# Attention and a mixture-of-experts feed-forward in one block, the tail of the first beside the start of the second

## The edit

Both parts are now written into one block, so each engine goes from attention into the feed-forward by its own program, with semaphores in place of the block's end. The buffers of both parts share memory as before, and are put in another order, so that those of the feed-forward that are written first lie on those of attention that are read last. The first pair is turned between the two last weighings, and its chunks begin behind `router_turn(8)`. What followed attention in turn is spread over the first pair's chunks by `late_beside`. The exponential is taken behind chunk 0 of the second pair. The 12 steps of the routing move from pair 0 and 1 to pair 1 and the start of pair 2, the count from the end of pair 0 to behind chunk 3 of pair 1, and the last `sort` from chunk 1 to chunk 2 of pair 3. The staging loads of the first expert's weights wait for the row maxima.

```diff
+            bank = ps_out[:] if t > ROUTED_IN_TURN and t % 2 else ps_max[:, 0]
...
-            act.wait_ge(weighted, KV * B)
-            act.wait_ge(job_done["out_b1"], B - 1)
-            nc.scalar.activation(out_t[:, 1, 2:4, :], ps_out[:], ACT.Copy).then_inc(out_copied, 1)
-            for st in range(ST):
+            def last_out():
+                act.wait_ge(weighted, KV * B)
+                act.wait_ge(job_done["out_b1"], B - 1)
+                nc.scalar.activation(out_t[:, 1, 2:4, :], ps_out[:], ACT.Copy).then_inc(out_copied, 1)
+
+            def take_last(st):
                 take_out(B - 1, B - 1, f"out_b{st}")
-            for t in range(ROUTED_IN_TURN, NT):
+
+            def late_copy(t):
                 act.wait_ge(token_turned, t + 1)
                 if t % GROUP == 0:
 
                     act.wait_ge(projected, t // GROUP - 1)
                 nc.scalar.activation(turned_tile(t), router_bank(t).rearrange("p (c s) -> p c s", s=P), ACT.Copy).then_inc(late_copied, 1)
-            act.wait_ge(max_subtracted, 1)
-            nc.scalar.activation(exps[:], exps[:], ACT.Exp).then_inc(exps_ready, 1)
-
-        @block.vector
-        def _(dve):
+
+            def exponential():
+                act.wait_ge(max_subtracted, 1)
+                nc.scalar.activation(exps[:], exps[:], ACT.Exp).then_inc(exps_ready, 1)
+
+            return last_out, take_last, late_copy, exponential
...
+                if slot in (2 * KV - 4, 2 * KV - 3):
+                    x_norm(slot - (2 * KV - 4))
...
-            router_copy(ROUTED_IN_TURN - 1)
-            router_logits(0)
-            router_normalize(ROUTED_IN_TURN + 1)
-            for st in range(ST):
+            def last_reciprocal(st):
                 normalize_out(B - 1, B - 1, f"out_b{st}")
-            router_normalize(ROUTED_IN_TURN + 2)
-            router_logits_t(1)
-            for t in range(NT - ST, NT):
-                bn_stats_2(t)
-
-            def router_meanwhile(i):
-
-                if i == 0:
-                    router_normalize(ROUTED_IN_TURN + 3)
-                if i == 2 * RSQRT_STEPS // 3:
-                    router_logits(1)
-
-            deviations(NT - 2 * ST, NT, mean2, rstd2, beside=router_meanwhile)
-            for t in (NT - 4, NT - 3):
-                router_normalize(t)
-            router_logits_t(2)
-            for t in (NT - 2, NT - 1):
-                router_normalize(t)
-            router_logits(2)
-            router_logits_t(3)
-            router_logits(3)
-            dve.wait_ge(logits_ready, NT // GROUP)
-            chain(nc.vector.tensor_reduce(newton[:], exps[:], AX_X, ALU.max))
-            nc.vector.tensor_tensor(exps[:], exps[:], newton[:].unsqueeze(2).to_broadcast([P, NT, NE]), ALU.subtract).then_inc(max_subtracted, 1)
-
-        @block.tensor
-        def _(pe):
+
+            def late_deviations():
+                for t in range(NT - ST, NT):
+                    bn_stats_2(t)
+                deviations(NT - 2 * ST, NT, mean2, rstd2)
+
+            def maxima():
+                dve.wait_ge(logits_ready, NT // GROUP)
+                chain(nc.vector.tensor_reduce(newton[:], exps[:], AX_X, ALU.max))
+                nc.vector.tensor_tensor(exps[:], exps[:], newton[:].unsqueeze(2).to_broadcast([P, NT, NE]), ALU.subtract).then_inc(max_subtracted, 1)
+
+            return last_reciprocal, late_deviations, maxima, router_copy, router_normalize, router_logits_t, router_logits
...
-            for tc in range(ST):
-                weigh(B - 1, B - 1, KV - 1, tc)
-            router_turn(ROUTED_IN_TURN)
-            router_turn(ROUTED_IN_TURN + 1)
-            for name, b in LAST_JOBS:
-                bank_free(*{"out_b0": ("out_a1", B - 1), "out_b1": ("out_b0", B - 1)}[name])
-                do_job(name, b, b)
-            project(1)
-            router_turn(ROUTED_IN_TURN + 2)
-            router_turn(ROUTED_IN_TURN + 3)
-            turn_back(1)
-            project(2)
-            router_turn(NT - 4)
-            router_turn(NT - 3)
-            turn_back(2)
-            router_turn(NT - 2)
-            router_turn(NT - 1)
-            project(3)
-            turn_back(3)
+            weigh(B - 1, B - 1, KV - 1, 0)
+            turn_pair(0)
+            weigh(B - 1, B - 1, KV - 1, 1)
+
+            def last_jobs():
+                for name, b in LAST_JOBS:
+                    bank_free(*{"out_b0": ("out_a1", B - 1), "out_b1": ("out_b0", B - 1)}[name])
+                    do_job(name, b, b)
+
+            return last_jobs, router_turn, project, turn_back
...
-        xt_high, xt_low = sb("xt_high", [P, EC, PAIR], F32R), sb("xt_low", [P, EC, PAIR], F32R)
-
-        x_in = sb("x_in", [P, 2, E])
+
+
         x_high, x_low = sb("x_high", [P, EC, P], F32R), sb("x_low", [P, EC, P], F32R)
-        gated = sb("gated", [P, HID])
         hidden = sb("hidden", [P, HC * P])
         h_high, h_low = sb("h_high", [P, HC, P], F32R), sb("h_low", [P, HC, P], F32R)
-        w_high, w_low = sb("w_high", [P, 2, W_COLS], F32R), sb("w_low", [P, 2, W_COLS], F32R)
+        to_sort = sb("to_sort", [P, 2, E])
         stage = sb("stage", [P, 2, UP_AT])
-        to_sort = sb("to_sort", [P, 2, E])
+        w_low = sb("w_low", [P, 2, W_COLS], F32R)
+
+        xt_high, xt_low = sb("xt_high", [P, EC, PAIR], F32R), sb("xt_low", [P, EC, PAIR], F32R)
+        x_in = sb("x_in", [P, 2, E])
+        gated = sb("gated", [P, HID])
+        w_high = sb("w_high", [P, 2, W_COLS], F32R)
         token = sb("token", [P, 1])
...
-        ps_c = psum("ps_c", [P, 3, 512])
+        ps_c = psum("ps_c", [P, 2, 512])
         ps_y = psum("ps_y", [P, 2, E])
-        ps_count = psum("ps_count", [P, 2, NT * NE])
-        ps_g, ps_u, ps_h = ps_c[:, 0], ps_c[:, 1], ps_c[:, 2, 0:HC * P].rearrange("p (c s) -> p c s", s=P)
+        ps_count = psum("ps_count", [P, 512])[:, 0:2 * NT * NE].rearrange("p (k n) -> p k n", k=2)
+        ps_c_last = psum("ps_c_last", [P, 512])
+        ps_g, ps_u, ps_h = ps_c[:, 0], ps_c[:, 1], ps_c_last[:, 0:HC * P].rearrange("p (c s) -> p c s", s=P)
...
+            load_high(0)
+
+            pool.wait_ge(earlier.max_subtracted, 1)
             for k in range(2):
                 splitter.load_stage(k)
-            load_high(0)
+            nc.gpsimd.memset(hidden[:, HID:], 0.0).then_inc(pad_set, 1)
+            nc.gpsimd.memset(token[:], 0.0).then_inc(pad_set, 1)
+            pool.wait_ge(pad_set, 2)
             subtract(0)
...
+            def late_beside(j):
+                if j == 0:
+                    for st in range(ST):
+                        take_last(st)
+                for t in {0: (9,), 1: (10,), 2: (11,), 3: (12, 13), 4: (14, 15)}.get(j, ()):
+                    late_copy(t)
+
             def pair(g):
                 for j in range(CHUNKS):
                     chunk(CHUNKS * g + j)
+                    if g == 0:
+                        late_beside(j)
+                    if (g, j) == (1, 0):
+                        exponential()
 
             pair_part(0)
+            last_out()
+            late_copy(ROUTED_IN_TURN)
...
+                if t == 0:
+
+                    dve.wait_ge(earlier.scored, 2 * KV * (B - 1))
...
-            beside = {(0, 0): (0,), (0, 1): (1,), (0, 2): (2,), (0, 3): (3,), (0, 6): (4, 5), (1, 0): (6, 7), (1, 1): (8, 9), (1, 2): (10, 11)}
-            sorts = {(1, 3): 3, (1, 4): 4, (1, 5): 5, (1, 6): 6, (2, 0): 7, (2, 1): 8, (2, 2): 9, (2, 3): 10, (2, 4): 11, (2, 5): 12,
-                     (2, 6): 13, (3, 0): 14, (3, 1): 15}
+            last_reciprocal, late_deviations, maxima, router_copy, router_normalize, router_logits_t, router_logits = earlier.vector(dve, x_norm)
+
+
+            def late_beside(j):
+                if j == 0:
+                    for st in range(ST):
+                        last_reciprocal(st)
+                    router_logits_t(1)
+                    router_normalize(ROUTED_IN_TURN + 2)
+                elif j == 1:
+                    router_logits(1)
+                    router_normalize(ROUTED_IN_TURN + 3)
+                elif j == 2:
+                    late_deviations()
+                    router_normalize(NT - 4)
+                    router_normalize(NT - 3)
+                elif j == 3:
+                    router_logits_t(2)
+                    router_normalize(NT - 2)
+                    router_normalize(NT - 1)
+                elif j == 4:
+                    router_logits(2)
+                    x_norm(2)
+                elif j == 5:
+                    x_norm(3)
+                    router_logits_t(3)
+                else:
+                    router_logits(3)
+                    maxima()
+
+
+
+            beside = {(1, 0): (0, 1), (1, 1): (2, 3), (1, 4): (4, 5), (1, 5): (6, 7), (1, 6): (8, 9), (2, 0): (10, 11)}
+            sorts = {(1, 2): (3,), (1, 3): (4,), (2, 1): (5,), (2, 2): (6,), (2, 3): (7, 8), (2, 4): (9,), (2, 5): (10,), (2, 6): (11,),
+                     (3, 0): (12, 13), (3, 1): (14,), (3, 2): (15,)}
 
```

(177 more changed lines are left out.)

11 lines of the change are left out of this document (4 added, 7 removed).

## The program it belongs to

```python
x = x + attention(layernorm(x), ctx_512, ctx_512)      # 8 x 256 tokens of 512, 32 query heads, 8 key/value heads of 16
h = layernorm(x)
scores = softmax(h @ gate_w)                           # 8 experts
topk_w, topk_idx = top_k(scores, 2)
routed = sum over the 2 chosen experts e of  topk_w * ((silu(h @ w_gate[e]) * (h @ w_up[e])) @ w_down[e])     # hidden 352
shared = (silu(h @ sw_gate) * (h @ sw_up)) @ sw_down   # hidden 704, all tokens
x = x + routed + shared
```

## Where the time went without the edit

| what | before |
|---|---|
| time, median of 3 runs | 780.59 us (780.52 to 780.81) |
| the profiled execution's own time | 778.39 us |
| its span | 776.6 us |
| PE busy | 719.6 us (93%) |
| weight loads (PEld) | 566.2 us (73%) |
| DVE | 456.4 us (59%) |
| GpSimd (POOL) | 356.5 us (46%) |
| ACT | 296.2 us (38%) |
| granted TensorE clock, mean of the span | 0.989 of full |

### Profiler output for the unedited kernel

One profiled execution on the slowest core, in us unless ns is written; L12 is line 12 of the kernel. 1 busy time (PEld: TensorE's weight loads), 2 busy tenths in 40 slices (PEclk: granted clock), 3 DMA queues, 4 the chain that ended last, 5 costly groups with the idle time before them and its releaser, 6 DMA issues. The chain is left out here.

```text
span 776.6 us, 17756 instructions
## 1 busy us (share of the span) xinstructions
PE 719.6 (93%) x6106; PEld 566.2 (73%) x6107; DVE 456.4 (59%) x941; ACT 296.2 (38%) x508; POOL 356.5 (46%) x414
## 2 busy tenths in 40 slices
PE   1688999999899877899999999999999999999998
PEld 1344455555455446798899999999999999989986
DVE  6789888888799773855433333333333333466445
ACT  3736777777677743212222222222222212222121
POOL 4234636636699433616524566375253700075120
PEclk9999999999999998999999999999999999999999
DMA  9945556556998875304426688488565722166241
GB/s 315 234 95 156 161 113 168 151 106 183 279 244 246 250 217 176 123 28 191 163 95 180 198 251 250 148 263 255 165 209 165 227 81 68 42 187 194 95 123 55
DMA packets 115332, 133.00 MB, mean 171 GB/s; under 512 B 6960, under 2 KB 87344, under 8 KB 115280
## 3 DMA queue, kind: packets, MB, share of 16 engines
q1 hardware_dynamic: 90144, 72.12, 32.2%
q0 software_dynamic: 25136, 60.17, 25.4%
HBM read 82.98 MB, written 49.02 MB: 170 GB/s over the span
## 5 line engine op out<-in xcount | busy, mean ns | idle before, releaser
L692 DVE TENSOR_REDUCE maxes<-ps_max 128x2 f32<-128x512 f32 x224 | 148.2, 684 | 19.0 <-PE ps_max L975 16.9
L622 ACT ACTIVATE probs<-ps_score 128x1024 f32<-128x1024 f32 x128 | 130.9, 1025 | 51.3 <-PE ps_score L988 50.9
L1845 PE MATMUL ps_c<-w_high,x_high 128*128 x312 | 104.0, 333 | 0.0
L1807 PE MATMUL ps_c<-xt_high,shared_high 128*128 128x256 f32 x352 | 101.2, 287 | 1.4 <-DVE xt_low L1621 1.4
L1845 PE MATMUL ps_c<-w_high,x_low 128*128 x312 | 100.6, 322 | 0.0
L1845 PE MATMUL ps_c<-w_low,x_high 128*128 x312 | 100.3, 321 | 0.0
L1807 PE MATMUL ps_c<-xt_high,shared_low 128*128 128x256 f32 x352 | 100.2, 285 | 0.0
L1807 PE MATMUL ps_c<-xt_low,shared_high 128*128 128x256 f32 x352 | 100.2, 285 | 0.0
L1182 POOL TENSOR_TENSOR w_low<-stage,w_high 128x704 fp32r<-128x704 f32 (+2 forms) x64 | 85.8, 1364 | 26.7 <-DMA w_high<-in_L_ffn_w_gate_dram 26.2
L1650 DVE TENSOR_TENSOR hidden<-ps_c,gated 128x352 f32<-128x352 f32 x39 | 20.5, 525 | 127.0 <-ACT gated L1569 127.0
L975 PE MATMUL ps_max<-k_stack,q_stack 96*32 96x256 bf16 (+1 forms) x1096 | 90.2, 276 | 2.4 <-DVE maxes L692 2.3
(11 more groups left out here) (197 smaller groups left out, 1376.6 us busy)
## 6 DMA issues: line engine op xcount, KB each, us to landing
q_stack<-q_scr SPq DMA_DIRECT2D x14, 768.0 KB, 6.0
x_sorted<-zero SPq DMA_DIRECT2D x8, 1280.0 KB, 12.4
x_in<-x_sorted SPq DMA_DIRECT2D x39, 256.0 KB, 2.9
y_sorted<-to_sort SPq DMA_DIRECT2D x39, 256.0 KB, 2.4
stage<-in_L_ffn_w_gate_dram POOLq DMA_DIRECT2D x8, 704.0 KB, 5.1
stage<-in_L_ffn_w_up_dram POOLq DMA_DIRECT2D x8, 704.0 KB, 5.2
w_high<-in_L_ffn_w_gate_dram POOLq DMA_DIRECT2D x8, 704.0 KB, 5.8
w_high<-in_L_ffn_w_up_dram POOLq DMA_DIRECT2D x8, 704.0 KB, 7.1
```

The costliest lines, as they stand in the source:

```text
L622: nc.scalar.activation(probs[:, k % 2, tc], ps_score[:, tc], ACT.Exp, scale=SCALE).then_inc(exp_done, 1)
L692: nc.vector.tensor_reduce(maxes[:, k // HALF, st, h:h + 2], ps_max[:, pair], AX_X, ALU.max).then_inc(max_taken, 1)
L1807: last = nc.tensor.matmul(bank[:, half * PAIR:(half + 1) * PAIR], w_part[:, col:col + P], x_part[:, e], start=(e == 0 and k == 0), stop=(e ...
L1845: last = nc.tensor.matmul(bank[:, 0:HID], x_part[:, c], w_part(P, cols), start=(c == 0 and k == 0), stop=(c == EC - 1 and k == 2))
```

## Timing with the edit

The edit cost 0.84% of the run time.

| what | before | after |
|---|---|---|
| time, median of 6 runs | 780.98 us (780.52 to 782.2) | 788.22 us (785.27 to 788.56) |
| ratio after/before | | 1.0084, 95% interval 1.0069 to 1.0099 |
| the profiled execution's own time | 778.39 us | 788.14 us |
| its span | 776.6 us | 786.4 us |
| PE busy | 719.6 us (93%) | 724.7 us (92%) |

The change made the kernel slower by 7.2 us. Its first aim was reached: the first chunk's matmul starts at 283.18 us, where before it was 301.93 us. But the first turn of a routed tile, at 401.19 us before, comes at 408.07 us. All that was gained, and more, is lost between the two.

The account below looks back on a forecast made before the run. PE was taken to set the end from 401.2 us on. Up to 15.5 us to be had, less some 10 us given back in new waits, left 5.5 us gained: 775.0 us, with 8 chances in 10 for 769.5 to 779.0.

Parts of the forecast that it names:

- 15.5 us to be had: Between 280 and 328 us: PE's 13.0 us of idle time plus about 2.5 us from the full clock, as upper limit.
- 10 us given back: New PE waits: 4 to 5 us in late work, about 2 us at the count, about 3.5 us before the first routed tile.
- PE sets the end from the first routed tile on: From 401.2 us on, the chain of waits is PE without a gap, and the change touches nothing there.
- Dense matmuls fill gaps of 13.0 us: Between 280 and 328 us, chunk matmuls fill PE's idle time: 9.4 us before the first chunk, 3.6 us at the count.
- clock term: Between 280 and 328 us, PE's work would take about 2.5 us less at the full clock, an estimate.
- The late work in the first pair: Late router's turns of tiles 12 and 13, last output job and second pair's turn come close behind their sources: 4 to 5 us.
- about 2 us remain: At the count, which waited 3.6 us before: routing steps 0 to 3 get three chunks, leaving about 2 us of wait.
- The last sort one chunk later and packed tighter: Before the first routed tile: last sort 2.9 us later, two sorts packed ahead, about 3.5 us of wait on transfers.
- The way to the other side: Later scatters make sorts hold up DVE, delaying the first routed tile; 18 us of waits give 783 us; slower had 0.06.

## Looking back

### Why the prediction was wrong

The main cause: the change starts the routing one pair of tiles too late and packs it tighter, and PE pays for that with waits and with half clock behind them. With the whole routing moved forward again, and everything else of the change kept, the kernel took 773.75 us, 6.4 us less than the kernel before beside it, where the changed kernel took 788.22 us, 7.2 us more. The late routing put alone into the kernel before raised it from 780.12 to 787.46 us. So the joined block with an early routing is worth some 6.4 us less time, and the late routing costs 7.3 us in the old form and 13.6 us in the new one.

The prediction was 775.0 us, 769.5 to 779.0, with 0.88 on faster, by 15.5 us to be had and 10 us given back. Point by point:

- *PE sets the end from the first routed tile on, so the question is how soon PE reaches it.* Right. It came at 408.07 us in place of 401.19 us, and behind it the change costs only what half clock at its start costs (17 matmuls in 5.99 us, 4.13 us before).
- *Dense matmuls fill gaps of 13.0 us, and half clock worth 2.5 us goes.* The gaps in front of the first chunk were filled: it starts 18.75 us sooner, with the late work beside it. That this is worth something is shown by the 773.75 us. But this step failed in its clock term, which was counted as a gain of 2.5 us while no new wait was charged for half clock. Half clock, at half of PE's busy time in it, costs 9.3 us after against 5.8 us before, so the term was a loss of 3.5 us, 6 us off. It has two parts. Between 280 and 328 us the gain was there and even larger, as busy time at half clock fell from 11.6 to 3.5 us, worth 4.1 us. Behind 328 us, where the kernel before has none, the new waits at the count, at the down projection and at the first sorted tile brought 15.1 us of it, which cost 7.6 us.
- *The late work in the first pair costs 4 to 5 us of waits.* Right: 2.3, 1.2, 0.8 and 0.4 us, 4.7 us together, the longest where the turn of tile 12 waits for that tile's normalisation, which stands behind its statistics.
- *Of the 3.6 us that the count waited before, about 2 us remain, as steps 0 to 3 now have three chunks until it.* This step failed: it was 4.8 us. With its half clock, and the shift of all that follows, moving the exponential and steps 0 to 3 forward alone was worth 7.9 us (779.45 us). The prediction started from the 3.6 us of before without asking what it was made of. Of the 4.8 us, 2.9 us come from GpSimd's subtraction of the first expert's weights, which holds DVE: with the subtraction held back, the wait was 1.9 us (the kernel took 785.78 us against 787.22 us beside it, not clearly less, as later steps were held in turn). That overlap is no invention of the change, which delays the steps and the subtraction together. In the kernel before, a copy ahead of the mask took 2.94 us beside the same subtraction, in place of 0.18 us, so most of its 3.6 us was this too (read from the trace, not tested). Of the 1.9 us that are left, 1.2 us is, by the trace, DVE's wait for the exponential, now taken behind chunk 0 of the second pair. With the late routing alone in the kernel before, where the exponential was long there and no subtraction ran beside the steps, the count waited for 0.6 us. So the number of chunks between the steps and the count, which the prediction reckoned with, was not what most of the wait hung on. That its 2 us is near the 1.9 us without the overlap is chance.
- *The last sort one chunk later and packed tighter gives about 3.5 us at the first sorted tile.* Right in size (4.0 us), and in part in cause: moving only the last sorts forward took the wait to 2.7 us and the kernel to 784.22 us (a gain not clear of noise), and it was gone only with the whole routing forward. The 6.9 us of half clock that came with it was left out.
- *The way to the other side: each sort waits for an earlier tile's scatter and holds DVE, the first routed tile comes later, and with 18 us of waits in all the kernel ends at 783 us.* Much of this happened, and being slower had been given only 0.06. DVE stood for scatters before as well (3.93 us for its longest wait, 3.87 us after), but waits of 2.00 us in pair 2 and 1.92 us in pair 3, among others, are new. In the trace the one of 2.00 us, and one of 0.70 us behind it, stand ahead of the chunk work that comes late to the down projection of pair 2: 3.4 us, a term that the sum had at nothing. The same 3.3 us came in the kernel before when only its routing was made late. But the longest wait, at the count, comes from no sort, and it took half clock on top of 16.9 us of waits to reach 788.22 us.

Waits of 16.9 us came back where 10 us were forecast: 2.8 us too few at the count, 3.4 us at the down projection, 0.5 us at the first sorted tile and about 0.2 us in the first pair. Half clock was 6 us off. Together that is 12.9 us, from the 5.5 us faster that were forecast to 7.4 us slower, by this reckoning; 7.2 us were measured.

With the subtraction beside it, DVE's product ended at 333.55 us and the subtraction at 333.39 us; without, the product took 0.29 us. The Trainium skill, "SBUF — State Buffer", section "Who interferes with whom", says that a DVE instruction with two inputs in that memory contends with a GpSimd instruction that reads it, and that issue order decides which of two such instructions blocks the other. The trace agrees that the product was held to the subtraction's end, but its recorded starts do not show the order: the product's is at 330.49 us and the subtraction's at 330.84 us, so by them the product came first and was held all the same.

### What to carry to other kernels

When work is moved behind something else to fill gaps, follow the chain that it feeds to its end: here steps, slots, 16 tiles of 2.5 us of scatters each on one engine, and a read back had little slack (0.3 us of wait before), so a start 21.6 us later could not be hidden. Let such a chain start as soon as its input is there, and fill the gaps with work that nobody waits for. Charge each new wait of PE also for the half clock that comes with it, and before a step of DVE is priced by a wait in an old trace, look there for what GpSimd ran beside it.

### What the runs showed of the hardware

- Most waits of PE of 1.7 us or more in this stretch came with half clock that outlasted them. The wait of 4.8 us at the count and the one of 4.0 us at the first sorted tile each had 6.9 us at a granted clock of 0.51, that is 1.2 GHz. Two waits of 1.7 us, 2.6 us apart, had 6.8 us at 0.50. With the last sorts forward a wait of 2.7 us had 3.4 us. The length of a wait did not decide it alone: the wait of 2.3 us in the first pair had 3.5 us at 0.51 in one profile of the changed kernel and none in the other, and none with the subtraction held, where the count's wait of 1.9 us had none either. The Trainium skill, "TensorE: Matmul & The Clock Gate", section "Part 1: The HAM clock gate (the "warmup" mystery)", says that the clock gate was only ever seen to pass 4 or 8 of 8 pulses, never 5, 6 or 7; the stretches at 0.50 to 0.51 among others at 1.00 agree.
- A DVE instruction of 0.2 to 0.3 us lasted 3.06 us (a product of two tiles), and 2.67 and 2.75 us (copies of 8 and 32 columns) while GpSimd subtracted; in the kernel before it was a copy of 32 columns, with 2.94 us. With the subtraction moved back by some 12 us another instruction was held, and most of the cost stayed.
- The joined kernels' first chunk began anywhere from 281.04 to 283.41 us in six profiles, although no edit touches attention, whose last weighings it follows. Part of the spread is there by 220 us: PE had been busy for 183.53 us by then in the changed kernel, and for 184.91 us with the exponential and steps 0 to 3 forward. It looks like a difference between executions, but the two profiles of the changed kernel lie together, at 283.18 and 283.41 us, and each other kernel has only one, so that it owes nothing to the edits is not shown. A difference of 2 us between two profiles says little by itself.
